# Row masks and staircase shift as 64 by 64 tile products; shift and key mask without a triangle as one-row products

## What was changed

- Mask in `row_scores`: instead of two 128 by 128 products for a pair of quads, four of 64 by 64 (two halves of query rows, two banks). `masks` keeps, on both halves of the partitions, the rows of one half of the queries at a time; it is broadcast over the four heads.
- A pair now holds quads (0, 2) and (1, 3) instead of (0, 1) and (2, 3), and the banks of `score` and the places of `negmax` and `probs` follow.
- Mask and shift in `key_scores`, masked stages: four 64 by 64 products a pair. `shift` is laid out by half of the heads (partitions 0 to 63 and 64 to 127) and by half of the keys; its rows 63 and 127 hold the row maximum. The window stage has one of the four split in two of half the columns.
- Stages without a triangle: the shift is a product of one row, four for a sequence, rows 0, 32, 64, 96 of a new tile `shift_row`; the key mask too, from `keyrow`, now bfloat16 and made once for all sequences at the start, through a DRAM tensor.
- SP sends the row maximum of a masked stage in six DMAs for a sequence instead of four (the two later quads of query positions go to both halves of keys); in the other stages in four.
- VectorE no longer makes the key mask in each sequence (`steps_of[96:97, ...]`); the setup has some more instructions.

```diff
-        masks = sb("masks", [128, 2, 512], BF16)
-        steps_of = sb("steps_of", [128, 8, 128], BF16)
+        masks = sb("masks", [128, 2, 2, S], BF16)
+        steps_of = sb("steps_of", [128, 2, 64], BF16)
...
-        shift = sb("shift", [128, 2, H, S], BF16)
+        shift = sb("shift", [128, 2, 2, H // 2, S], BF16)
+        shift_row = sb("shift_row", [128, 2, PER, S], BF16)
...
                         for quad in QUAD:
-                            sp.dma_start(shift[127:128, cp, :, quad],
-                                         negmaxT[quad.start:quad.start + H, cp, :]).then_inc(shift_in[cp], 16)
-
+                            row = negmaxT[quad.start:quad.start + H, cp, :]
+                            if cn in ROWED:
+                                sp.dma_start(shift_row[0:128:32, cp, :, quad], row).then_inc(shift_row_in[cp], 16)
+                                continue
+                            upto = 31 if STAGES[cn]["mask"] == "window" and quad.stop == S else 32
+                            sp.dma_start(shift[63:128:64, cp, 0, :, quad.start:quad.start + upto], row[:, 0:upto]) \
+                                .then_inc(shift_in[cp], 16)
+                            if quad.start >= 64:
+                                sp.dma_start(shift[63:128:64, cp, 1, :, quad], row).then_inc(shift_in[cp], 16)
+                    if e is not None and STAGES[n]["mask"] == "keys":
...
+                        sp.dma_start(keyrow[0:128:32, (par - NORM) % 4, :],
+                                     key_steps[:, bass.ts(e, S)].to_broadcast([4, S])).then_inc(key_in_sem[p], 16)
...
             def row_scores(n, b, g, p, p4, pair):
 
-                st, quads = STAGES[n], (2 * pair, 2 * pair + 1)
+                st, quads = STAGES[n], (pair, pair + 2)
...
-                for i in quads:
-                    if st["mask"] in ("window", "causal"):
-                        ins = mm(rowmax[:, i % 2, :], ident_bf[:], masks[:, int(st["mask"] == "causal"), :], first=False)
-                    elif st["mask"] == "keys":
-                        ins = mm(rowmax[:, i % 2, :], steps_of[:, ROW96, :],
-                                 steps_of[:, KEY_MASK + p4, :].unsqueeze(1).to_broadcast([128, PER, S]), first=False)
+                for a, i in enumerate(quads):
+                    ins = mm(rowmax[:, a, :], q_bf[QUAD[i], p, :], k_masked[QUAD[i], p], last=st["mask"] is None)
+                if st["mask"] in ("window", "causal"):
+                    for half in range(2):
+                        for a in range(2):
+                            rows = slice(64 * a, 64 * a + 64)
+                            ins = mm(rowmax[64 * half:64 * half + 64, a, :], ident_bf[rows, rows],
+                                     masks[rows, int(st["mask"] == "causal"), half, :].unsqueeze(1).to_broadcast([64, PER, S]),
+                                     first=False)
+                elif st["mask"] == "keys":
+                    for a, i in enumerate(quads):
+                        one = slice(32 * i, 32 * i + 1)
+                        ins = mm(rowmax[:, a, :], ones_bf[one, 0:S],
+                                 keyrow[one, p4, :].unsqueeze(1).to_broadcast([1, PER, S]), first=False)
...
             def key_scores(n, b, g, p, p4):
...
                 for pair in range(2):
-                    quads = (2 * pair, 2 * pair + 1)
-                    after(pe, exp_done, 2 * g + pair - 1)
-                    if st["mask"] == "window":
-                        for half, which in ((slice(0, 64), CAUSAL), (slice(64, 128), WINDOW_HI)):
-                            for i in quads:
-                                mm(score[:, i, :].rearrange("p (h q) -> p h q", q=S)[:, :, half], steps_of[:, which, :],
-                                   shift[:, p, PER * i:PER * i + PER, half], first=which == CAUSAL, last=False)
-                    elif st["mask"] == "keys":
-                        for i in quads:
-                            mm(score[:, i, :], steps_of[:, KEY_MASK + p4, :], ones_bf[:], last=False)
-                    else:
-                        for i in quads:
-                            mm(score[:, i, :], steps_of[:, CAUSAL if st["mask"] else NO_MASK, :],
-                               shift[:, p, PER * i:PER * i + PER, :], last=False)
+                    apart(pe, (exp_done, 2 * g + pair - 1))
+                    if st["mask"] in ("window", "causal"):
+                        for half in range(2):
+                            for a in range(2):
+                                rows = slice(64 * a, 64 * a + 64)
+                                to = score[64 * half:64 * half + 64, 2 * pair + a, :].rearrange("p (h q) -> p h q", q=S)
+                                src = shift[rows, p, half, PER * pair:PER * pair + PER, :]
+                                if st["mask"] == "window" and half == 0:
+                                    mm(to[:, :, 0:64], steps_of[rows, CAUSAL, :], src[:, :, 0:64], last=False)
+                                    mm(to[:, :, 64:128], steps_of[rows, WINDOW_LOW, :], src[:, :, 64:128],
+                                       first=False, last=False)
+                                else:
+                                    mm(to, steps_of[rows, CAUSAL, :], src, last=False)
+                if st["mask"] == "keys":
+                    for i in range(4):
+                        mm(score[:, bank[i], :], keyrow[one[i], p4, :], ones_bf[one[i], :], last=False)
+                elif not st["mask"]:
+                    for i in range(4):
+                        mm(score[:, bank[i], :], ones_bf[one[i], 0:S],
+                           shift_row[one[i], p].rearrange("o h q -> o (h q)"), last=False)
                 for i in range(4):
-                    ins = mm(score[:, i, :], kT[QUAD[i], p4, :], q_rows[QUAD[i], p4], first=False,
+                    ins = mm(score[:, bank[i], :], kT[QUAD[i], p4, :], q_rows[QUAD[i], p4], first=False,
                              last=st["mask"] != "keys")
                 if st["mask"] == "keys":
                     for i in range(4):
-                        ins = mm(score[:, i, :], steps_of[:, NO_MASK, :], shift[:, p, PER * i:PER * i + PER, :],
-                                 first=False)
+                        ins = mm(score[:, bank[i], :], ones_bf[one[i], 0:S],
+                                 shift_row[one[i], p].rearrange("o h q -> o (h q)"), first=False)
...
                     if a is not None:
                         a4 = (par - PROJECT) % 4
-                        if STAGES[an]["mask"] == "keys":
-
-                            dve.wait_ge(key_in_sem[ap], (a // 2 + 1) * 16)
-                            after(dve, score_ps, ag - 3)
-                            dve.tensor_scalar(steps_of[96:97, KEY_MASK + a4, :], keyrow[96:97, ap, :], BIG / SCALE,
-                                              -BIG / SCALE, ALU.mult, ALU.add).then_inc(keyrow_done, 1)
```

More of the change, by code:

```diff
@@ L90, in build @@
     packs = [pack0_in, pack1_in]
+    key_steps = nc.dram_tensor("key_steps", (1, T), BF16).ap()
     with ExitStack() as ctx:
@@ L193, in build @@
         rows_out = sb("rows_out", [128, 2, 4, D])
-        const_in, setup_done, zero_in, v_pair_zero, steps_zero, shift_base, ones_in = (sem(n) for n in "const_in setup_done zero_in v_pair_zero steps_zero shift_base ones_in".split())
+        const_in, setup_done, zero_in, v_pair_zero, steps_base, key_steps_done, key_steps_in, ones_in = (sem(n) for n in "const_in setup_done zero_in v_pair_zero steps_base key_steps_done key_steps_in ones_in".split())
         x_in_sem = [sem(f"x_in{c}") for c in range(4)]
@@ L200, in build @@
         shift_in = [sem(f"shift_in{p}") for p in range(2)]
+        shift_row_in = [sem(f"shift_row_in{p}") for p in range(2)]
         pack1_in_sem = [sem(f"pack1_in{p}") for p in range(2)]
@@ L291, in apart, with shift_landed, shift_read @@
             eng.sem_inc(carried[eng.engine])
-        def shift_count(n, b):
-            return (b // 2 + (B // 2 * n + 1)) * 64 + 16 * (n >= 1)
+        MASKED, ROWED = {0: 0, 2: 1, 3: 2}, {1: 0, 4: 1}
+        def shift_landed(n, b, p):
+            if n in MASKED:
+                return shift_in[p], (b // 2 + (B // 2 * MASKED[n] + 1)) * 96 + 16 * (n >= 2)
+            return shift_row_in[p], (b // 2 + (B // 2 * ROWED[n] + 1)) * 64
+        def shift_read(n, b, p):
+            if isinstance(b, int) and b < 2:
+                return shift_landed(n - 1, B + b - 2, p) if n else (shift_in[p], 0)
+            semaphore, count = shift_landed(n, b, p)
+            return semaphore, count - (96 if n in MASKED else 64)
         def start(eng):
@@ L299, in start @@
             eng.wait_ge(setup_done, SETUP)
-        N_CONST, SETUP = 12, 22
+        N_CONST, SETUP = 13, 31
         layer_of = {2: 0, 4: 1}
@@ L323, in _ @@
             sp.wait_ge(setup_done, SETUP)
-            sp.dma_start(steps_of[127:128, 0:KEY_MASK, :], ones_bf[0:1, 0:S].unsqueeze(1).to_broadcast([1, KEY_MASK, S])) \
```

(72 more changed lines are left out.)

19 lines of the change are left out of this document (12 added, 7 removed).

## What the kernel has to compute

```python
# layer 0 self attention
allowed = (j <= i) & (i - j < WINDOW)                  # WINDOW = 64
scores = jnp.where(allowed[None, None], scores, -jnp.inf)
attn = jax.nn.softmax(scores, axis=-1)
...
# layer 1 cross attention; mask is (32, 128) and all ones in this input
scores = scores - 1e+30 * (1.0 - m)
weights = jax.nn.softmax(scores, axis=-1)
...
x = x + _L0_attn_ref(_layernorm(x), ...)               # window
x = x + _L0_xattn_ref(_layernorm(x), ctx_1024, ctx_1024, ...)   # no mask
x = x + _L0_ffn_ref(_layernorm(x), ...)                # causal attention, then 16 experts
x = x + _L1_attn_ref(_layernorm(x), ...)               # causal, rotary
x = x + _L1_xattn_ref(_layernorm(x), ctx_1024, ctx_1024, mask_BxS2_ff1, ...)   # key mask
x = x + _L1_ffn_ref(x, ...)                            # 8 experts
```

## The kernel as it stood

| | before |
|---|---|
| median of 3 runs | 1708.92 us (1708.33 to 1708.97) |
| the profiled execution | 1709.74 us, span 1707.8 us |
| TensorE (PE) busy | 1425.5 us, 83% |
| VectorE (DVE) busy | 967.4 us, 57% |
| ScalarE (ACT) busy | 836.4 us, 49% |
| GpSimd (POOL) busy | 771.8 us, 45% |
| mean granted TensorE clock | 0.911 |
| products rowmax<-masks | 384, 120.8 us |
| products score<-shift | 768, 166.8 us |

### Its profile

One profiled execution on the slowest core, in us unless ns is written; L12 is line 12 of the kernel. 1 busy time (PEld: TensorE's weight loads), 2 busy tenths in 40 slices (PEclk: granted clock), 3 DMA queues, 4 the chain that ended last, 5 costly groups with the idle time before them and its releaser, 6 DMA issues. The chain is left out here.

```text
span 1707.8 us, 43781 instructions
## 1 busy us (share of the span) xinstructions
PE 1425.5 (83%) x12804; PEld 875.2 (51%) x12804; DVE 967.4 (57%) x2558; ACT 836.4 (49%) x1870; POOL 771.8 (45%) x1410
## 2 busy tenths in 40 slices
PE   3999999999999992799577878889999993999900
PEld 1566655555555552577344445555555552777600
DVE  3666777777788882322355555557888874000132
ACT  1566666666766762444143444445656652544300
POOL 2444344444477876000355555553567664000076
PEclk8999999999999996899788888889999996999955
DMA  3111124433000001465100000000010002555422
GB/s 124 46 44 44 44 74 106 106 106 96 2 18 20 19 20 44 138 183 162 33 15 15 13 13 13 13 12 12 18 29 26 28 24 60 146 146 153 119 74 74
DMA packets 119980, 103.76 MB, mean 61 GB/s; under 512 B 33062, under 2 KB 97990, under 8 KB 119622
## 3 DMA queue, kind: packets, MB, share of 16 engines
q1 hardware_dynamic: 111686, 85.72, 18.0%
q0 software_dynamic: 8192, 16.79, 3.5%
HBM read 55.38 MB, written 46.14 MB: 59 GB/s over the span
## 5 line engine op out<-in xcount | busy, mean ns | idle before, releaser
L850 DVE TENSOR_REDUCE negmax<-rowmax 128x8 bf16<-128x1024 f32 x320 | 391.5, 1224 | 194.3 <-PE rowmax L435 193.0
L669 ACT ACTIVATE probs<-score 128x1024 f32<-128x1024 f32 x320 | 328.8, 1027 | 165.6 <-PE score L435 164.4
L1210 POOL DMA_INDIRECT moved<-expert_out,index x128 | 124.9, 976 | 460.4 <-DMA expert_out<-rows_out 329.9
L435 PE MATMUL out_bank<-probs,v_pair 128*32 128x128 f32 x5120 | 192.3, 296 | 2.3 <-issue 0.2
L435 PE MATMUL rowmax<-k_masked,q_bf 32*128 32x512 bf16 x640 | 126.4, 390 | 76.7 <-POOL k_masked L1273 74.8
L435 PE MATMUL score<-q_rows,kT 32*128 32x512 f32 x1280 | 183.0, 641 | 0.0
L1273 POOL TENSOR_TENSOR k_masked<-kT,quad_head 128x512 bf16<-128x512 f32 x160 | 172.4, 1077 | 23.5 <-ACT kT L750 17.8
L802 ACT ACTIVATE hidden<-score,pack 128x512 f32<-128x512 f32 x156 | 106.4, 687 | 149.2 <-PE score L435 148.6
L1236 POOL TENSOR_SCALAR vareps<-moments 128x1 f32<-128x1 f32 (+1 forms) x174 | 40.5, 233 | 301.2 <-DVE moments L924 247.8
L435 PE MATMUL score<-shift,steps_of 128*128 128x512 bf16 (+1 forms) x768 | 166.8, 347 | 7.8 <-DMA shift<-negmaxT 5.9
L435 PEld LDWEIGHTS out_bank<-probs,v_pair 128*32 128x32 f32 x5120 | 144.8, 117 | 32.1 <-issue 28.0
(11 more groups left out here) (179 smaller groups left out, 2409.7 us busy)
## 6 DMA issues: line engine op xcount, KB each, us to landing
expert_in<-hidden SPq DMA_DIRECT2D x32, 520.0 KB
tile_rows<-expert_in SPq DMA_DIRECT2D x55, 256.0 KB, 3.6
pack<-in_pack SPq DMA_DIRECT2D x39, 320.0 KB, 3.1
shift<-negmaxT SPq DMA_DIRECT2D x640, 1.0 KB
pack<-in_pack SPq DMA_DIRECT2D x39, 258.0 KB, 3.0
expert_out<-rows_out SPq DMA_DIRECT2D x39, 256.0 KB, 3.2
expert_in<-hidden SPq DMA_DIRECT2D x32, 256.0 KB
ctxT<-in_ctx SPq DMA_DIRECT2D x64, 64.0 KB, 3.0
```

The source lines that it names most:

```text
L435: return pe.matmul(dst, lhsT, rhs, start=first, stop=last)
L669: act.activation(probs[:, kp, 2 * PER * pair:2 * PER * pair + 2 * PER, :].rearrange("p h q -> p (h q)"), score[:, 2 * pair:2 * pair + 2, : ...
L850: dve.tensor_reduce(negmax[:, cp, 2 * PER * pair:2 * PER * pair + 2 * PER], rowmax[:].rearrange("p b (h k) -> p (b h) k", k=S), X_AXIS, AL ...
L1210: pool.indirect_dma_start(out=moved[l][:, p, k, :], out_offset=None, in_=eout[l], in_offset=bass.IndirectOffsetOnAxis(ap=index[l][:, p, k: ...
```

## Measured

The kernel now needs 2.7% less time.

The changed kernel took 1662.66 us (median of 4 runs, 1661.12 to 1665.57) beside 1708.95 us for the kernel before on the same chip: a ratio of 0.973, 95% interval 0.971 to 0.975, or 46 us less. The profiled execution has a span of 1660.1 us and a mean granted TensorE clock of 0.906 (0.911 before).

A forecast was written before the change was run, and what follows sets the result against it. The prediction took TensorE as the limit nearly everywhere in the attention stages, with 161 us of its work removed; on the path, 32 x (0.2 + 0.45 + 2 x 0.4 + 0.9) = 75 us, giving 1636 us, range 1595 to 1680.

The forecast's parts named there:

- five terms: Savings per sequence: window 0.2 us, no mask 0.45, two causal stages 0.4 each, key mask 0.9; times 32 gives 75 us.
- TensorE is the limit nearly everywhere: Attention stages: TensorE busy 331 of 340 us from 60 to 400 us, and 149.49 of 160 from 1090 to 1250.
- Tiles of 64x64 run concurrently: Masks and shifts: if four 64x64 tiles run side by side like the 128x32 products, a masked sequence saves 0.88 us of TensorE.
- 0.22 for each further one: Mask products: two full 512-column ones take 0.61 us and one 0.39, so each further one costs 0.22 us.
- Key-mask stage, 0.9 us a sequence: Key-mask stage: sends four DMAs and also loses its VectorE step, so about 0.9 us less a sequence.
- 1.76 us a sequence: Key-mask stage: TensorE work removed from each sequence, counted as 8 x 0.22 us.
- Window stage, 0.2 us a sequence: Window stage: six DMAs bring the shift row about to where the next shift product stands, leaving 0.2 us gain a sequence.
- the 1.2 of the prediction: Masked stages: six DMAs instead of four, which hold the SP queue 2.43 us, make the shift row arrive 1.2 us later.
- 0.88 us a sequence: Masked sequences: TensorE time saved if the four 64x64 tiles run side by side, 4 x 0.22 us.
- No-mask stage, 0.45 us a sequence: Stage without mask: the loop through k_masked leaves 0.45 us of gain a sequence.
- Causal stages, 0.4 us a sequence: Both causal stages: already waiting for k_masked, they gain only the mask product inside that loop and what else is left, 0.4 us.

## Review

### Why the prediction was right, and where it was not

The forecast was 1636 us (1595 to 1680), faster; measured were 1662.66 us. Direction and range hold, the mechanism in part. The expected gain of 73 us (its terms add up to 75) came out as 46, because three of its five terms (the stage without mask and the two causal stages) were too large. Its premise, that TensorE is the limit nearly everywhere, is borne out for the key-mask stage alone.

**The main cause.** Products on separate tiles of TensorE's array run side by side, and TensorE was the limit in the key-mask stage: busy 119.70 of 120 us there before, 103.27 after. Four one-row products on four row groups take 0.40 us where four full ones take 1.02, though a single one lasts as long as a full one (382 and 377 ns). With every one-row product made full height, and all else as changed, the kernel took 1705.2 us: 42.5 of the 46 us were gone. With the one-row products kept and the 64x64 tiles undone it took 1677.05 us, so they give 32.5 of the 46 us against the order and layout of before (full-height products in the new order are 4 us dearer in each of their two stages than the old ones were). The key-mask stage alone went from 231.8 us before to 202.3 after. The other 14 us came with the 64x64 tiles, most of them in the window stage, where they take 0.18 us out of the loop that sets the usual step.

**Tiles of 64x64 run concurrently: right.** The argument came from the 128x32 products with the values (32 in 1.08 us). The shift of a sequence fell from 1.04 to 0.63 us, as forecast (0.44 less, here 0.41). (The 0.39 us that the prediction took for one full product belongs to products of 32 rows; a full one lasts 0.38 to 0.40, so its 0.22 for each further one stands.) The mask of one pair was to save 0.22; the time from its first product to the next product on TensorE fell only from 0.45 us (202.46 to 202.91 before) to 0.34 (151.09 to 151.43 after), that from the pair's row scores to VectorE's reduction by 0.18 (0.96 to 0.78 in the median). What the other 0.1 us in front of the next product is was not tested. The Trainium skill, "TensorEngine Tiling (Array Packing)", "Key Properties", has "Mode switching requires drain"; the mask stands between products of 32 rows and of 128, and a drain there would be of this kind, but no run here separates it. The 64x64 tiles are worth 1677.05 - 1662.66 = 14 us of time.

**Key-mask stage, 0.9 us a sequence, VectorE's lost step given as one reason: wrong as a reason, right in the sum.** That step, making the key mask in each sequence, took 0.61 us in the median. The kernel with full-height products lacks it too, and its key-mask stage took 236.2 us. The stage gained 29.5 us, forecast were 28.8; the 0.9 had no working behind it, so that it was met this closely is partly luck. TensorE's removed work was 1.76 us a sequence by the prediction's count, and the gain ended sooner, where GpSimd's queue became the limit: with one addition of 0.46 us taken from GpSimd the stage gained another 3.7 us after the change and none before it.

**Window stage, 0.2 us a sequence because six DMAs land later: the size right (8.6 us against 6.4), the reason wrong.** Six DMAs hold SP's queue 3.26 us (153.28 to 156.54) against 2.43 for four, so 0.83 us longer and not the 1.2 of the prediction, and a seventh DMA added to the six cost 3.6 us in that stage where a binding queue would have cost 16. What sets the step is a loop of two engines. VectorE makes the second reduction of the row maximum, the transpose, `q_rows`, the reciprocal, `att` and the addition behind it (`x_all<-x_all,out_bank`). In the code TensorE waits for that addition (`resid_done`) before the products with the values; then come the projections and the second row scores with their mask, which release the next second reduction. The table has the legs of this loop, also with one more VectorE copy put between the transpose and `q_rows`, and with the one-row products made full height; medians in us over the steps between 80 and 220 us (window) and 255 and 405 us (no mask):

| kernel, stage | second reduction to end of the addition | to the values' products | to the next second reduction | step |
|---|---|---|---|---|
| before, window | 2.98 | 0.35 | 2.84 | 6.17 |
| changed, window | 2.98 | 0.35 | 2.66 | 5.99 |
| with the VectorE copy, window | 3.29 | 0.35 | 2.66 | 6.30 |
| before, no mask | 2.98 | 0.37 | 2.31 | 5.74 |
| changed, no mask | 2.98 | 0.35 | 2.31 | 5.64 |
| with the VectorE copy, no mask | 3.64 | 0.35 | 2.31 | 6.30 |
| full-height products, no mask | 2.97 | 0.52 | 2.31 | 5.81 |

The loop set the window stage's usual step before the change too. A copy on VectorE that held up `q_rows` by 0.30 us made its first leg 0.31 longer and the step 0.30. Of the removed TensorE work only one pair's mask lies in it, and that is the whole 0.18 us by which the last leg and the step fell; the shift products lie outside it. Counting the engine's work (0.88 us a sequence) told what was removed, not what was in the loop. (32 steps of 0.18 us are 5.8 of the stage's 8.6 us; the rest lies in steps that differ from the usual one and was not taken apart.)

**No-mask stage, 0.45 us a sequence: the step that failed.** It gained 5.6 us, not 14.4. The slack was read off one wait only, the way through `k_masked`. The same loop of VectorE and TensorE binds here, and it holds none of the removed products: its three legs are nearly the same before and after (5.66 and 5.64 us together), and of the usual step only the 0.1 us by which it stood above them went. The VectorE copy, which held up `q_rows` by 0.64 us here, made the step 0.65 longer. The changed kernel also waits for both halves of the previous exponentials before its four shift products, where the old order let the first pair go earlier; TensorE waits 7.3 us in all for them there, outside the loop. With full-height products in the new order the values' products start late (0.52 us after the addition instead of 0.35) and this stage took 188.8 us, 4.2 more than before: with TensorE that full, the new order costs something. The new order was not tried by itself.

**Causal stages, 0.4 us a sequence: the second step that failed.** They gained 2.8 and 1.9 us, not 12.8 each. It was seen that TensorE waits for `k_masked` there, but some of TensorE's saving was booked all the same. Beside the router the causal stage is set by GpSimd's own queue, 7.2 us a sequence before and after, and a saving on TensorE does nothing to it: only the first eight sequences, before the router starts, got shorter (6.30 to 5.88 us each, 3.4 us). With one GpSimd addition of 0.46 us left out the stage gained 9.2 us before the change and 9.3 after. In the rotary stage TensorE's wait for `k_masked` rose from 41.1 to 48.3 us (860 to 1060 us of each trace); that GpSimd (its gathers and the rotary products) sets it is read from the trace, not tested.

**TensorE's clock** was not in the forecast's sum. A less busy TensorE might have lost some of it; the mean granted clock fell only from 0.911 to 0.906, and in the key-mask stage it was 1.00 (2.4 GHz) before and after.

### What to carry to other kernels

Before booking the work that a change takes from the busiest engine, find the loop that sets the step: follow one instruction to its own next turn, through every engine and semaphore, and count only the removed work that lies on that way. From 60 to 400 us of the kernel before, TensorE was busy 97% of the time and VectorE 72%, and the loop that set the step ran through both. And a quick test for a suspected link is to make it longer by a known time: if the step grows one for one, it binds. Here a VectorE copy that came 0.30 and 0.64 us in the way made the steps 0.30 and 0.65 us longer.

Products with few rows are cheap when they go to different row groups of the array (four in 0.40 us against 1.02): a mask or a shift that is the same for all rows needs one row, not 128.

### What the runs showed that was not expected

A float32 copy of 128 by 128 on VectorE took 0.184 us at best and 0.941 at worst (median 0.463) in the kernel with one more such copy in each sequence of the window and no-mask stages. In one step of either stage it began while GpSimd made `k_masked` (151.14 to 152.18 and 300.89 to 301.93 us) and ended 0.08 us after it (152.26 and 302.01). Of the 64 copies 62 began so, and each of them ended 0.07 to 0.09 us after `k_masked`, whatever its own length, as if it had waited for GpSimd; the two that did not took 0.18 us. The key-mask step that the change removed did the same: at 1245.43 us of the kernel before it took 0.77 us and ended 0.09 us after `k_masked`, and at its shortest it took 0.22. The Trainium skill says in "SBUF — State Buffer", "SBUF: two separate sides", that VectorE in a two-port mode, which a float32 copy within SBUF triggers, and GpSimd take a shared pair of ports as an exclusive lock for the whole instruction; by that rule the trace agrees. `q_rows`, which reads PSUM, took 0.73 us in the changed kernel and 0.74 in the one with the copy beside the same GpSimd work.
